# The turn of the second half's expert rows behind the turns of x, and x's third tap ahead of the residual's shift

## What was changed

The change touches the opening of the scan in rounds 1, 2 and 3. On TensorE the four transposes of the second half of the expert rows (`xf`) move from before the projections `("BC", 1, w)` to behind the transposes of x, and TensorE's wait for ScalarE's copy of them moves to the scan's second product. On ScalarE that copy moves behind the copies of x. On VectorE x's third tap moves ahead of the subtraction of the shift from the residual's second half (in the rounds before the last).

```diff
@@ tensor
                 for c in range(DC):
                     linear(pe, ("Z", c), w_in, slice(c * P, (c + 1) * P), r)
-                if r > 0:
-                    transposes(pe, "moe", 4, xf, 1, r - 1)
                 for w in range(2):
                     project_bc(1, w)
@@ tensor
                     mm.then_inc(plan.fills(("XT", c)), 1)
 
+                if r > 0:
+                    transposes(pe, "moe", 4, xf, 1, r - 1)
                 pe.wait_ge(*plan.drained(("XT", 1), r))
-                if r > 0:
-                    pe.wait_ge(*plan.drained(("T", "moe", 1), r - 1))
@@ tensor, scan
                     if p + 2 < PAIRS:
                         for b in range(2):
+                            if p == 0 and b == 1 and r > 0:
+                                pe.wait_ge(*plan.drained(("T", "moe", 1), r - 1))
                             states_times_queries(2 * p + b)
@@ scalar
-                if r > 0:
-                    turned("moe", 1, r - 1)
                 act.wait_ge(pads_zero, PADS)
                 for w in range(2):
                     first_tap(("BC", 1, w), bc[:, 1, w, :], 3 + 16 * w)
@@ scalar
                     ins.then_inc(plan.drains(("XT", c)), 1)
+                if r > 0:
+                    turned("moe", 1, r - 1)
                 act.wait_ge(*plan.drained("cumT", r))
@@ vector
                 routed_norm(1)
+                if r < LAST:
+                    tap_x(r + 1, 3)
                 take_shift(1, 3).then_inc(x3_ready.sem, 1)
                 if r == LAST:
                     shared_gate(1, 0, 1, LAST)
-                if r < LAST:
-                    tap_x(r + 1, 3)
```

## The program it belongs to

```python
x = x + _layernorm(_L0_attn_ref(_layernorm(x), ...))   # mixer: in_proj, causal conv over 4 taps, scan, gate, ffn
x = x + _layernorm(_L0_ffn_ref(_layernorm(x), ...))    # linear + top-2 low rank experts
x = x + _layernorm(_L1_attn_ref(_layernorm(x), ...))   # causal attention
x = x + _layernorm(_L1_ffn_ref(_layernorm(x), ...))    # top-4 of 64 experts, shared experts
```

## Baseline

| what | value |
|---|---|
| time, median of three | 1093.74 us |
| the profiled execution's own time | 1091.22 us |
| its span | 1089.5 us |
| TensorE matmul busy | 1000.3 us (92%) |
| TensorE weight load busy | 608.9 us (56%) |
| VectorE busy | 784.7 us (72%) |
| ScalarE busy | 548.7 us (50%) |
| GpSimd busy | 391.8 us (36%) |
| chain that ended last, by engine | TensorE 62%, VectorE 16%, ScalarE 8%, issue 7%, GpSimd 3%, DMA 3% |
| granted TensorE clock, mean | 0.989 of full speed |

### Profiler output for the unedited kernel

How to read it: one execution, slowest core, us unless ns; L and a number is a source line. 1 busy time by engine, 2 the same in 40 slices (tenths; PEclk the granted TensorE clock), 3 DMA queues, 4 the chain that set the end, 5 groups by cost and what they waited for, 6 DMA issues and landing times.

```text
span 1089.5 us, 22197 instructions
## 1 busy us (share of the span) xinstructions
PE 1000.3 (92%) x8288; PEld 608.9 (56%) x8288; DVE 784.7 (72%) x1763; ACT 548.7 (50%) x1178; POOL 391.8 (36%) x605
## 2 busy tenths in 40 slices
PE   6999899988999999988999999988999999989676
PEld 3445546654555666654545666654555666657442
DVE  5888635778889765778889755778889645677436
ACT  4888621345888321445888321446888321431212
POOL 3466301132676111132676011132676001141652
PEclk9999999999999999999999999999999999999888
DMA  6889400003445000003444000003445804105567
GB/s 222 295 293 312 155 1 20 1 2 100 146 129 150 5 1 20 20 2 101 146 135 146 2 1 20 20 2 100 147 143 152 201 1 108 29 2 155 163 231 301
DMA packets 74746, 113.84 MB, mean 104 GB/s; under 512 B 6167, under 2 KB 64542, under 8 KB 73744
## 3 DMA queue, kind: packets, MB, share of 16 engines
q1 hardware_dynamic: 71952, 104.63, 31.0%
q0 software_dynamic: 1536, 3.60, 1.1%
q10 hardware_dynamic: 1152, 4.19, 1.0%
HBM read 93.60 MB, written 19.40 MB: 104 GB/s over the span
## 4 chain that ended last, share of the span: by engine, by line
PE 62%; DVE 16%; ACT 8%; issue 7%; POOL 3%; DMA 3%; SPq 1%; DVEq 0%; POOLq 0%; ACTq 0%
PE bank L991 23%; PE bank L1088 5%; PE bank L1183 4%; PE bank L1300 3%; PE bank L1200 2%; DVE hf L1926 2%; PE bank L1103 2%; PE bank L1004 2%; DMA x<-cum_dram 2%; PE bank L1348 2%; PE bank L1402 2%; PE bank L1405 2%; DVE nmax L2376 1%; POOL rs L1752 1%; DVE stats L2090 1%
## 5 line engine op out<-in xcount | busy, mean ns | idle before, releaser
L991 PE MATMUL bank<-uT,w_in 128*128 128x512 f32 (+1 forms) x584 | 273.4, 607 | 3.5 <-DVE hf L1940 2.9
L1926 DVE SCALAR_TENSOR_TENSOR hf<-bank,conv_w,hf 128x510 f32<-128x510 f32 (+2 forms) x224 | 162.8, 743 | 35.7 <-ACT nmax L1599 20.2
L991 PEld LDWEIGHTS bank<-uT,w_in 128*128 128x128 f32 (+1 forms) x584 | 102.4, 188 | 122.4 <-issue 91.6
L1752 POOL TENSOR_TENSOR rs<-ve,half 128x2 f32<-128x2 f32 x56 | 38.9, 695 | 273.8 <-DVE ve L2079 273.7
L1582 ACT ACTIVATE hf<-bank,conv_b,conv_w 128x512 f32<-128x512 f32 x128 | 99.1, 775 | 51.1 <-PE bank L991 50.6
L991 PE MATMUL bank<-uT,w_gu 128*128 128x512 f32 x224 | 98.5, 593 | 0.0
L1183 PE MATMUL bank<-hf 64*64 64x128 f32 (+3 forms) x2048 | 88.1, 303 | 9.6 <-POOL hf L1815 4.3
L1183 PEld LDWEIGHTS bank<-hf 64*64 64x64 f32 x2048 | 74.0, 133 | 39.3 <-issue 31.4
L1560 ACT ACTIVATE xc<-bank 128x512 f32<-128x512 f32 x44 | 26.3, 597 | 104.1 <-PE bank L991 77.0
L2376 DVE TENSOR_REDUCE nmax<-bank 128x2 f32<-128x256 f32 (+1 forms) x128 | 65.0, 552 | 17.8 <-PE bank L1405 15.8
L991 PEld LDWEIGHTS bank<-uT,w_gu 128*128 128x128 f32 x224 | 42.3, 190 | 47.9 <-issue 47.4
(11 more groups left out here) (356 smaller groups left out, 2154.1 us busy)
## 6 DMA issues: line engine op xcount, KB each, us to landing
hf<-cum_dram SPq DMA_DIRECT2D x32, 384.0 KB, 3.6
dec<-cum_dram SPq DMA_DIRECT2D x32, 384.0 KB, 4.0
tmp<-cum_dram SPq DMA_DIRECT2D x32, 384.0 KB, 3.6
x<-cum_dram SPq DMA_DIRECT2D x32, 384.0 KB, 3.9
y_dram<-xf SPq DMA_DIRECT2D x16, 512.0 KB, 6.5
w_in<-in_w_in SPq DMA_DIRECT2D x1, 3584.0 KB, 11.4
w_in<-in_w_egu SPq DMA_DIRECT2D x6, 512.0 KB, 9.4
w_in<-y_dram ACTq DMA_DIRECT2D x5, 512.0 KB, 9.5
```

Source lines behind the costliest of these rows:

```text
L991: mm = pe.matmul(plan[key][0:n, :], w[:, k, cols], uT[:, k, :], start=k == 0, stop=k == DC - 1)
L1752: pool.tensor_tensor(rs[:, cols], ve[:, cols], half[:, cols], ALU.pow).then_inc(rstd_ready.sem, 1)
L1926: ins = dve.scalar_tensor_tensor(d, x, conv_w[:, j, TAPS - 1 - s:TAPS - s], d, ALU.mult, ALU.add)
```

## A guess before measuring

The prediction took the first decays, the smallest of three gains, to set the pace: 1.5 us earlier in each of three openings, 3 x 1.5 = 4.5 us off the kernel before, giving 1089.2 us, range 1085.5 to 1094.0.

## Measured

Change in run time: -0.49%.

The changed kernel takes 1088.79 us, the median of 17 runs (1087.21 to 1091.75), against 1093.87 us for the kernel before, the median of as many (1091.02 to 1098.24). The ratio is 0.9951, with a 95% interval from 0.9943 to 0.9959, so the change is worth about 5 us.

A forecast was written before the change was run, and what follows sets the result against it.

The forecast's parts named there:

- What leaves TensorE's path: Scan opening on TensorE: 1.55 us wait for bank 5 and 0.63 us of expert-row transposes leave the projections' path, 2.18 us.
- The copy of the expert rows: ScalarE in the opening: this 0.60 us copy now follows x's copies, so the first decays come only about 1.55 us earlier.
- TensorE's first product: Scan's first product on TensorE: starts at about 757.2 instead of 759.04, when the first pair's taps are done, 1.8 us earlier.
- The first decays set the pace: Opening: decays at about 760.3 let VectorE's first weighting start 1.5 us earlier, the smallest gain; three openings give 4.5 us.
- VectorE's work between the expert rows and the taps of B and C: VectorE in the opening: work up to 752.8 keeps its sum; the 1.61 us wait before the first weighting nearly vanishes.
- The strongest way to a slower kernel: Residual's shift ends some 1.4 us later, delaying store and reload; scans lose about 1 us each beyond the gain, 1097 us; given little.

## Afterwards

### Why the time came out as forecast, and which step missed

Forecast were 1089.2 us and a gain of 4.5 us; measured are 1088.79 us and a gain of 5.1 us. An opening is the stretch of a scan from x's second tap to VectorE's first weighting of a product with the decays; it was 13.9 us long and is now 12.2 us. The main cause is the place of the expert rows' four transposes in TensorE's order. They stood ahead of projections that the scan needs, and they waited 1.55 us for a bank that x's third tap had not yet freed. With that move alone, on TensorE and ScalarE, the kernel took 1089.44 us against 1094.27 us, and the three openings were as short as with the whole change, 12.2 us against 13.9 us.

Point by point:

- **What leaves TensorE's path: 1.55 us of waiting and 0.63 us of transposes, 2.18 us.** Right. The turns of x (L1045) start 8.31 us behind x's second tap before (756.23 - 747.92) and 6.13 us behind it after (751.23 - 745.10), 2.18 us less. The prediction put them at 756.4 before, 0.17 us too late, which changes nothing in this difference.
- **The copy of the expert rows now lies behind x's copies on ScalarE and takes 0.60 us of this back.** Right as a mechanism, and a little over-sized: it cost 0.49 us. The copy starts at 753.84, while the last of x's copies ends at 753.20 + 0.79 = 753.99, so 0.15 us of its 0.63 us overlap with the instruction ahead. The table load, in contrast, starts only when the copy is through. When ScalarE made the copy twice, the opening grew by 0.50 us. The Trainium skill, in "ScalarE: Activation LUTs", section "What ACT_TABLE_LOAD costs", says that back-to-back ACTIVATEs overlap by about 93 ns. This trace agrees for the pieces of a decay (755.78 + 0.51 against 756.20, 0.09 us) and shows more, 0.15 us, for the copy.
- **TensorE's first product comes 1.8 us earlier, when VectorE's taps of the first pair are done.** This missed in cause and size. It came 2.18 us earlier (11.12 us behind x's second tap before, 8.94 us after), and what it waited for was ScalarE's copy of x, 0.30 us, because the taps were done sooner than forecast. With the third tap left late it did wait for the taps and came 1.63 us earlier (9.49 us). The time is untouched, as this product does not set the pace.
- **The first decays set the pace, 1.5 us for each of three openings, 4.5 us in all.** Right, with a size that was a little low: 1.69 us each, 5.07 us in all, since 2.18 - 0.49 = 1.69. Of the 0.19 us that the forecast lacked in each opening, 0.11 are the copy and the rest is rounding, as 2.18 - 0.60 is 1.58 and not 1.5. That ScalarE and not TensorE's first product paces the opening is shown by two runs: with the tap late that product came 0.55 us later and the first weighting stayed, and with the copy doubled the first product stayed and the first weighting came 0.50 us later.
- **VectorE's work between the expert rows and the taps of B and C stays the same sum, and its wait of 1.61 us nearly vanishes.** This step missed. From the write of `xf` to the taps of B and C it was 3.52 us (749.24 to 752.76) and became 2.91 us (746.41 to 749.32), and 0.77 us of the wait were left. The residual's shift took 1.11 us before and takes 0.60 us behind the tap (last section). With the turn moved and the tap left late, VectorE's sum is the old one and the wait is 0.17 us, as forecast for the whole change. The step cost the forecast nothing, because ScalarE was the later of the two in either order.
- **The strongest way to a slower kernel: the shift ends 1.4 us later, and its store and the reload of the buffer with decay rows follow.** It did not come about, and the shift itself ended only 0.68 us later in the opening (3.62 us behind x's second tap before, 4.30 us after). SyncE's queue after:

```profile
747.66 1.78 SPq L906 DMA_DIRECT2D xn_dram<-xf  x4
749.55 0.38 SPq L909 DMA_DIRECT2D x_dram<-x  x1
752.84 0.38 SPq L889 DMA_DIRECT2D x<-cum_dram  x1
```

The store of the shifted residual (L909) is issued 4.45 us behind x's second tap in both kernels (752.37 - 747.92 before, 749.55 - 745.10 after). The shift ends at 749.40 after, and four stores of the expert rows occupy the queue until 749.44, so its delay hides behind them. The reload is issued 7.76 us behind the second tap before (755.68) and 7.74 us after.

What the earlier tap adds to the moved turn is then nothing that these openings show: 12.21 us with it, 12.21 and 12.22 us without it. By itself, in the old order, it makes the three openings 1.55, 1.14 and 1.13 us shorter, 3.8 of the 5.07 us, and the kernel with that move alone took 1089.88 us against 1094.27 us. It shortens TensorE's wait for the bank from 1.55 to 0.41 us in two of the openings, and to nothing in one where GpSimd's late rows let VectorE through sooner. The two moves attack the same wait, so their gains do not add up.

The gain is passed on behind the openings with small losses: 5.07 us in the openings, 4.5 us at the feed-forward of the last round. The scans behind the openings are 0.13, 0.28 and 0.00 us longer after than before, measured from the first weighting to the feed-forward, and for these tenths no cause was looked for. The timed gain of 5.1 us (by the interval of the ratio, 4.5 to 6.2 us) lies at or above the 4.5 us that this single pair of traces shows until the last norms, and whether the difference is more than the scatter between executions is open.

### What to carry to other kernels

In an engine that works in order, ask of each piece of side work which resource it waits for and who needs the pieces behind it. Work that nobody wants soon belongs behind the work that feeds the critical path, even where it takes only 0.6 us itself, since its wait of 1.55 us was the larger part. Price such a move at the engine that is last to be ready (here ScalarE with the decays) and not at the engine that is freed: 2.18 us were freed and 1.69 us arrived. Two changes that shorten the same wait are not worth their sum. Compare the same stretch in two traces rather than whole spans: the three openings of one trace agreed within 0.01 us in four of the five kernels (in the fifth, late rows moved one by 0.42 us), while the timed executions of one kernel lie up to 10 us apart.

### What the runs showed of the hardware

VectorE's subtraction of the shift, two instructions on SBUF operands, took 1.11 us when it met GpSimd's additions on the decay rows and 0.60 us when it did not. GpSimd before:

```profile
749.48 1.49 POOL L1798 TENSOR_TENSOR dec<-dec,late_keys 128x256 f32<-128x256 f32 x2
750.93 0.86 POOL L1794 TENSOR_SCALAR_AFFINE_SELECT tmp<-tmp 128x256 f32<-128x256 f32 x2
```

and after:

```profile
746.66 1.49 POOL L1798 TENSOR_TENSOR dec<-dec,late_keys 128x256 f32<-128x256 f32 x2
748.11 0.76 POOL L1794 TENSOR_SCALAR_AFFINE_SELECT tmp<-tmp 128x256 f32<-128x256 f32 x2
```

Before, the shift starts at 750.43 while the pair of additions (L1798) runs from 749.48 to 750.97, and the chain of waits has a gap of 0.45 us inside the shift until 751.04, just behind the additions' end. After, it starts at 748.80, behind the additions' end at 748.15, and needs 0.60 us. x's third tap, with one operand in PSUM, takes 1.39 us where it begins beside the additions (747.49) and 1.38 us where it does not (751.45). In the first opening of the changed kernel the additions came 0.96 us late, after a wait for their rows, and there the shift took 1.24 us even in its new place while the two instructions on `xf` took 0.82 instead of 1.15 us. So the cost follows the overlap with GpSimd's work and not the place in the program. The additions cost most. In the first opening of the kernel with the tap moved alone, late rows put the shift (263.74 to 264.49) beside GpSimd's two selects (L1794) instead: it took 0.75 us, and the selects took 1.00 us, against 0.76 us where the shift hardly meets them and 0.86 us in the rows of before. So both engines pay. That it is a shared port is the reading of the Trainium skill, in "SBUF — State Buffer", section "Who interferes with whom": a VectorE instruction in a two-port mode and a GpSimd one exclude each other for a whole instruction, and one with at most one SBUF input outside these modes does not contend. The durations above agree with it, but no run here took GpSimd's additions away or shows in which mode the shift ran, so the port itself is argued and not shown.
